# Attention and ternary feed-forward on one core: shift transposed by VectorE in four groups, lead of 14, transposed down products, ternary setup in turn 0

**Trace summary.** How to read it: one execution, slowest core, us unless ns; L and a number is a source line. 1 busy time by engine, 2 the same in 40 slices (tenths; PEclk the granted TensorE clock), 3 DMA queues, 4 the chain that set the end, 5 groups by cost and what they waited for, 6 DMA issues and landing times.

```text
span 1033.3 us, 24458 instructions
## 1 busy us (share of the span) xinstructions
PE 856.9 (83%) x9197; PEld 367.1 (36%) x9197; DVE 806.4 (78%) x1489; ACT 757.6 (73%) x1043; POOL 649.7 (63%) x1217
## 2 busy tenths in 40 slices
PE   3347888899998989998999989899989998888844
PEld 1102333343433334343434333343434343333322
DVE  2478988979797979889797979798897969794321
ACT  2204777888888888888888888888888887878742
POOL 5412547577766667676777666676767767455752
PEclk9998999999999999999999999999999999999976
DMA  3345343425134251525152342516251423300000
GB/s 99 83 96 87 84 84 84 84 56 108 47 96 82 64 114 54 109 69 94 54 108 49 98 81 63 114 54 115 63 93 53 94 55 79 49 13 23 23 4 17
DMA packets 100646, 74.92 MB, mean 73 GB/s; under 512 B 8488, under 2 KB 100392, under 8 KB 100520
## 3 DMA queue, kind: packets, MB, share of 16 engines
q1 hardware_dynamic: 100528, 73.36, 32.5%
HBM read 39.19 MB, written 34.08 MB: 71 GB/s over the span
## 4 chain that ended last, share of the span: by engine, by line
PE 59%; ACT 18%; issue 11%; DVE 5%; POOL 4%; DMA 2%; SPq 1%; POOLq 0%; ACTq 0%; DVEq 0%
PE sums L380 12%; ACT probs L591 11%; PE ring L341 10%; PE ring L355 8%; PE misc L439 6%; PE ring L365 6%; PE sums L389 5%; PE sums L384 4%; ACT xr L513 2%; DVE neg_max L682 2%; ACT a_out L513 2%; PE misc L417 2%; PE misc L412 2%; PE misc L423 1%; PE misc L451 1%
## 5 line engine op out<-in xcount | busy, mean ns | idle before, releaser
L682 DVE TENSOR_REDUCE neg_max<-ring 128x2 f32<-128x1024 f32 x512 | 619.0, 1216 | 117.1 <-PE ring L355 110.7
L591 ACT ACTIVATE probs<-ring 128x1024 f32<-128x1024 f32 x512 | 512.2, 1022 | 150.0 <-PE ring L341 146.0
L877 POOL TENSOR_SCALAR_AFFINE_SELECT diag<-probs 128x256 f32<-128x256 f32 x512 | 209.5, 410 | 285.9 <-ACT probs L591 263.9
L355 PE MATMUL ring<-k_rows,q_rows 48*128 48x512 bf16 x1024 | 202.1, 393 | 86.3 <-ACT probs L591 70.1
L341 PE MATMUL ring<-q_rows,k_rows 50*128 50x512 bf16 x1024 | 199.1, 387 | 7.8 <-DVE neg_max L682 6.5
L380 PE MATMUL sums<-probs,v_one 128*32 128x512 f32 (+3 forms) x2048 | 192.4, 448 | 0.6 <-DVE sums_t L734 0.3
L389 PE MATMUL sums<-probs,v_one 128*32 128x128 f32 (+2 forms) x1536 | 118.3, 380 | 0.0
L355 PEld LDWEIGHTS ring<-k_rows,q_rows 48*128 48x128 bf16 x1024 | 50.1, 95 | 155.3 <-ACT probs L591 115.5
L384 PE MATMUL sums<-diag,v_only 128*32 128x128 f32 x2048 | 103.4, 274 | 1.3 <-POOL diag L877 1.3
L341 PEld LDWEIGHTS ring<-q_rows,k_rows 50*128 50x128 bf16 x1024 | 49.1, 93 | 154.6 <-issue 104.0
L384 PEld LDWEIGHTS sums<-diag,v_only 128*32 128x32 f32 x2048 | 65.3, 110 | 77.1 <-issue 45.3
(11 more groups left out here) (116 smaller groups left out, 1016.4 us busy)
## 6 DMA issues: line engine op xcount, KB each, us to landing
part_dram<-parts SPq DMA_DIRECT2D x192, 128.0 KB, 2.4
q_rows<-part_dram SPq DMA_DIRECT2D x32, 384.0 KB, 5.9
k_rows<-part_dram SPq DMA_DIRECT2D x32, 384.0 KB, 10.0
x_in<-in_L_attn_embedded_dram SPq DMA_DIRECT2D x16, 256.0 KB, 3.1
xn_dram<-xn SPq DMA_DIRECT2D x16, 256.0 KB, 2.4
xn_res<-xn_dram SPq DMA_DIRECT2D x16, 256.0 KB, 2.9
x_res<-in_L_attn_embedded_dram SPq DMA_DIRECT2D x16, 256.0 KB, 2.9
out_dram<-o_sb SPq DMA_DIRECT2D x16, 256.0 KB, 2.3
```

The costliest lines, as they stand in the source:

```text
L355: last = nc.tensor.matmul(ring_of("max", b, u)[:, hp, :], q_rows[b % 2][r:r + ROWS, pair, qt * P:(qt + 1) * P], k_rows[b % 2][r:r + ROWS, ...
L591: nc.scalar.activation(probs[s % RING][:, :, :], ring_of("score", b, s)[:, :, :], ACT.Exp, scale=INV_SQRT_S).then_inc(sm["exp_done"], 1)
L682: nc.vector.tensor_reduce(neg_max[:, 2 * (u // T):2 * (u // T) + 2, u % T], ring_of("max", b, u)[:, :, :], AX_X, ALU.max, negate=True).the ...
L877: nc.gpsimd.affine_select(out=diag[s % RING][:, :, :], in_=probs[s % RING][:, :, kt * P:(kt + 1) * P], compare_op=ALU.is_ge, fill=0.0, bas ...
```

**Timings so far.**

| | before |
|---|---|
| time, median of 3 runs | 1033.24 us (1032.93 to 1037.15) |
| the profiled execution's own time | 1035.03 us |
| span of its profile | 1033.3 us |
| TensorE matmuls busy | 856.9 us (83%) |
| VectorE busy | 806.4 us (78%) |
| ScalarE busy | 757.6 us (73%) |
| GpSimd busy | 649.7 us (63%) |
| chain that ended last | PE 59%, ACT 18%, issue 11%, DVE 5%, POOL 4% |
| row maxima (L682, VectorE) | 512 x 1216 ns |
| exp (L591, ScalarE) | 512 x 1022 ns |
| down products (L439) | 512 matmul instructions, 72.5 us |
| up products (L365) | 128 matmul instructions, 66.3 us |
| copy of t out of PSUM (L586, ScalarE) | 16 x 586 ns |
| copy of the shift out of PSUM (L562, ScalarE) | 32 x 255 ns |
| transpose of the sums (L734, VectorE, 128x512 f32) | 32 x 717 ns |
| TensorE busy in 500 to 560 us | 54.69 of 60 us |
| VectorE busy in 500 to 560 us | 51.95 of 60 us |

**Reference program.**

```python
def block(x):                                   # x: (16, 512, 128)
    e = norm(x)
    q, k, v = (heads(e @ W.T + b) for W, b in ((Wq, bq), (Wk, bk), (Wv, bv)))   # 16 heads of 8
    p = softmax(q @ k.T / sqrt(512), axis=-1)
    p = p * triu(ones(512, 512))                # mask after the softmax
    a = norm(e + p @ v) * gamma + beta
    x = x + norm(a)
    h = gelu(ternary_linear(norm(x), w_up))     # 128 -> 512, exact gelu
    return x + norm(ternary_linear(h, w_down))  # 512 -> 128

def ternary_linear(x, w):
    alpha = mean(abs(w))
    w_t = sign(w) * (abs(w) > 0.5 * alpha)
    return (x / (rms(x) + 1e-8)) @ w_t.T
```

**Patch.**

- The split shift goes through VectorE's own 32x32 block transpose, in four groups of 8 units and not two of 16, and no more through TensorE and ScalarE. Four stores and two loads per group carry it to the rows.
- LEAD is 14 and not 24; the rows are loaded at -30 and not -32, in batch 0 the q rows at -54 and the k rows at -44.
- The down products are computed transposed, four matmuls of 512 columns for each batch and not sixteen of 128. VectorE transposes the 32x32 blocks out of PSUM, and 16 transfers put them in place in `t_sb`. The copy by ScalarE goes.
- Three of the sixteen sum steps of a turn are divided between two slots (`HALVED`).
- The ternary weights are made in slots 2 to 19 of turn 0 and not in slot -56, through `misc`; the zeroing of the value tiles moves from slot -56 to -78.
- `x1` is kept in `z`, and the output in `t_sb`.

```diff
-LEAD = 24
+LEAD = 14
-SETUP = -56
+HALVED = (2, 10, 26)
...
+            def rows_in(b, which):
+                wait(sp, sm["parts_stored"], 12 * DMA * (b + 1) if b else 6 * DMA * (which + 1))
...
             def shift_out(b, g):
-                wait(sp, sm["shift_copied"], 2 * b + g + 1)
-                wait(sp, sm["shift_loaded"], 4 * DMA * b + 2 * DMA * (g - 1))
-                sp.dma_start(shift_dram[g].rearrange("c h (t q) -> (c h t) q", t=T),
-                             shiftT[g][:, :]).then_inc(sm["shift_stored"], DMA)
-                wait(sp, sm["shift_stored"], 2 * DMA * b + DMA * (g + 1))
+                wait(sp, sm["shift_turned"], 4 * b + g + 1)
+                wait(sp, sm["shift_loaded"], 8 * DMA * b + 2 * DMA * (g - 3))
+                for a in range(4):
+                    sp.dma_start(shift_dram[g].rearrange("c h (t a i) -> (c h t) a i", t=T, a=4)[:, a, :],
+                                 shift_b[g][32 * a:32 * a + 32, :]).then_inc(sm["shift_stored"], DMA)
+                wait(sp, sm["shift_stored"], 16 * DMA * b + 4 * DMA * (g + 1))
                 for hp in range(2):
                     r = TILE * hp + ROWS
-                    sp.dma_start(q_rows[b % 2][r:r + 2, 4 * g:4 * g + 4, :],
+                    sp.dma_start(q_rows[b % 2][r:r + 2, 2 * g:2 * g + 2, :],
...
+            def t_move(b):
+                wait(sp, sm["t_turned"], b + 1)
+                wait(sp, sm["stored"], DMA * b)
+                for a in range(4):
+                    for c in range(4):
+                        sp.dma_start(t_sb[32 * c:32 * c + 32, :, 32 * a:32 * a + 32],
+                                     t_b[32 * a:32 * a + 32, :, c, :]).then_inc(sm["t_moved"], DMA)
...
-                if due(n, -32) is not None:
-                    rows_in(due(n, -32))
-                if due(n, -6) is not None:
-                    shift_out(due(n, -6), 0)
-                if due(n, 10) is not None:
-                    shift_out(due(n, 10), 1)
+                if due(n, -54) == 0:
+                    rows_in(0, 0)
+                if due(n, -44) == 0:
+                    rows_in(0, 1)
+                for g, at in enumerate((-7, 1, 9, 17)):
+                    if due(n, at) is not None:
+                        shift_out(due(n, at), g)
+                if due(n, -30) is not None and due(n, -30) > 0:
+                    rows_in(due(n, -30), 0)
+                    rows_in(due(n, -30), 1)
...
+                if due(n, 82) is not None:
+                    t_move(due(n, 82))
...
-                if s % 16 == 0:
-                    wait(pe, sm["shift_loaded"], 4 * DMA * b + 2 * DMA * (s // 16 + 1))
+                if s % 8 == 0:
+                    wait(pe, sm["shift_loaded"], 8 * DMA * b + 2 * DMA * (s // 8 + 1))
...
-            def down(b, t):
-                if t == 0:
-                    take_misc(sm["t_copied"], b + 1)
-                    wait(pe, sm["gelu_done"], 2 * b + 2)
+            def down(b, f):
+                if f == 0:
+                    take_misc(sm["t_turned"], b + 1)
                     if b == 0:
                         pe.wait_ge(sm["down_centred"], 1)
-                for f in range(FT):
-                    last = nc.tensor.matmul(misc_t[:, t, :], hT[:, f, t * P:(t + 1) * P], downT[:, f, :],
-                                            start=f == 0, stop=f == FT - 1)
-                if t == T - 1:
+                wait(pe, sm["gelu_done"], 2 * b + 1 + f // 2)
+                last = nc.tensor.matmul(misc[:, :], downT[:, f, :], hT[:, f, :], start=f == 0, stop=f == FT - 1)
+                if f == FT - 1:
                     last.then_inc(sm["t_ready"], 1)
...
-                if step_at(n) and step_at(n)[2] == 1:
-                    sum_step(step_at(n)[0], step_at(n)[1])
+                if step_at(n):
+                    b, w, half = step_at(n)
+                    if (n - half) % UNITS in HALVED:
+                        sum_step(b, w, half)
+                    elif half == 1:
+                        sum_step(b, w, 0)
+                        sum_step(b, w, 1)
...
+                if n == 4:
+                    setup_sums()
+                for k, at in enumerate((12, 16)):
+                    if n == at:
+                        setup_turn(k)
...
+            def turn_shift(b, g):
+                wait(dve, sm["shift_lo"], 4 * b + g + 1)
+                wait(dve, sm["shift_stored"], 16 * DMA * b + 4 * DMA * (g - 3))
+                nc.vector.transpose(shift_b[g][:, :], shift[g][:, :, :, :].rearrange("p c h t -> p (c h t)")
+                                    ).then_inc(sm["shift_turned"], 1)
...
+            def turn_t(b):
+                wait(dve, sm["t_ready"], b + 1)
+                wait(dve, sm["t_moved"], 16 * DMA * b)
+                nc.vector.transpose(t_b[:, :, :, :].rearrange("p t a i -> p (t a i)"), misc[:, :]
+                                    ).then_inc(sm["t_turned"], 1)
...
-                if due(n, -9) is not None:
-                    split_shift(due(n, -9), 0)
-                if due(n, 7) is not None:
-                    split_shift(due(n, 7), 1)
+                for g, at in enumerate((-7, 1, 9, 17)):
+                    if due(n, at) is not None:
+                        split_shift(due(n, at), g)
+                        turn_shift(due(n, at), g)
...
+                if due(n, 82) is not None:
+                    turn_t(due(n, 82))
                 if due(n, 86) is not None:
                     square_sums(due(n, 86))
-                for half, at in enumerate((86, 89)):
-                    if due(n, at) is not None:
-                        wait(dve, sm["t_copied"], due(n, at) + 1)
+                for half, at in enumerate((87, 89)):
+                    if due(n, at) is not None:
+                        wait(dve, sm["t_moved"], 16 * DMA * (due(n, at) + 1))
                         statistics("d", t_sb, half)
...
-                if n == SETUP:
-                    setup_ff()
-                if n == 0:
+                if n == 2:
+                    setup_abs()
+                if n == 5:
+                    setup_threshold()
+                for k, at in enumerate((6, 12)):
+                    if n == at:
+                        setup_compare(k)
+                    if n == at + 1:
+                        setup_sign(k)
+                    if n == at + 2:
+                        setup_difference(k)
+                    if n == at + 3:
+                        setup_ternary(k)
+                if n == 19:
                     centre_down()
```

More of the change, by code:

```diff
@@ L136, in build @@
         neg_max = sb("neg_max", [P, H, T])
-        shift = [sb(f"shift{g}", [P, 2, H // 2, T], BF16) for g in range(2)]
-        shiftT = [sb(f"shiftT{g}", [2 * (H // 2) * T, P], BF16) for g in range(2)]
+        shift = [sb(f"shift{g}", [P, 2, 4, T], BF16) for g in range(4)]
+        shift_b = [sb(f"shift_b{g}", [P, 32], BF16) for g in range(4)]
         probs = [sb(f"probs{n}", [P, 2, S]) for n in range(RING)]
@@ L234, in parts_out @@
                                  parts[:, part, which, :]).then_inc(sm["parts_stored"], DMA)
[L236 to L243, removed]
@@ L245, in shift_out @@
-            def shift_out(b, g):
-                wait(sp, sm["shift_copied"], 2 * b + g + 1)
-                wait(sp, sm["shift_loaded"], 4 * DMA * b + 2 * DMA * (g - 1))
-                sp.dma_start(shift_dram[g].rearrange("c h (t q) -> (c h t) q", t=T),
-                             shiftT[g][:, :]).then_inc(sm["shift_stored"], DMA)
-                wait(sp, sm["shift_stored"], 2 * DMA * b + DMA * (g + 1))
+            def rows_in(b, which):
+                wait(sp, sm["parts_stored"], 12 * DMA * (b + 1) if b else 6 * DMA * (which + 1))
+                if which == 0:
+                    wait(sp, sm["scoresT_ready"], UNITS * (b - 1))
+                rows = (q_rows, k_rows)[which]
+                for hp in range(2):
+                    sp.dma_start(rows[b % 2][TILE * hp:TILE * hp + ROWS, :, :],
+                                 part_dram[which].rearrange("(r hp) k q -> hp k r q", hp=2)[hp]
+                                 ).then_inc(sm["rows_loaded"], DMA)
@@ L318, in _, with setup_sums, setup_turn @@
             last.then_inc(sm["w_transposed"], 1)
-            def setup_ff():
-                pe.wait_ge(sm["ones_made"], 1)
+            def setup_sums():
+                take_misc(sm["thr_done"], 1)
                 pe.wait_ge(sm["abs_done"], 1)
-                nc.tensor.matmul(sums[:, 0:2], ones[:, :], ff_abs[:, 0, :], start=True, stop=True
+                nc.tensor.matmul(misc[:, 0:2], ones[:, :], ff_abs[:, 0, :], start=True, stop=True
                                  ).then_inc(sm["abs_summed"], 1)
[L325 to L329, removed]
+            def setup_turn(n):
+                take_misc(sm["ffT_copied"], n + 1)
+                pe.wait_ge(sm["ternary_done"], n + 1)
+                for t in range(FT):
```

(80 more changed lines are left out.)

63 lines of the change are left out of this document (15 added, 48 removed).

**Predicted.** No one engine was taken as full in mid-run, VectorE nearest, the chain alternating between TensorE and exp. 1033 - 18 + 7 - 12 + 3 - 15 + 8 = 1006 us, given as 1010 us, range 982 to 1045 us.

**After the run.** New time over old: 1.1115, so slower.

The changed kernel takes 1149.31 us (1147.98 to 1151.95), the kernel before 1033.58 us in the same comparison (1032.93 to 1037.15). The ratio is 1.1115, with a 95% interval of 1.1081 to 1.1149: 11% slower, against a forecast of 1010 us.

A forecast was written before the change was run, and what follows sets the result against it.

The forecast's parts named there:

- A late t stops VectorE, but only by 1.5 us a turn: Each turn: VectorE reads t about 9 us after its transpose, stalls for the moves and loses 1.5 of 2.5 us.
- The queue as a cost only to t: SyncE's queue, each turn: sixteen t moves need 8 to 10 us and land some 2 us later; the sum counts VectorE's stall.
- No term for the clock: Whole run: the forecast's sum had no figure for a change in TensorE's granted clock.
- The rest of the change gains 2.5 us a turn: Each turn: fewer ScalarE copies and three divided steps gain 2.5 us together; net 1 us in 15 turns, 15 us.
- The setup costs 7 us in the first turn, and the lead 3 us near the end: Turn 0: ternary setup competes with row maxima, 7 us; near the end, maxima join slots of scores, 3 us.
- The start gains 18 us from the setup and the early rows and 12 us from the lead: Start: setup moved away, some 14 us; early q rows, about 4 us; ten slots of only maxima go, 12 us.
- The down products hardly shrink: Each turn: the down products take 4 x 1.09 us and were to hardly shrink.
- The end loses 8 us: End: the last batch waits for the sixteen t moves in the open, 8 us.
- The strongest way to a slower kernel, near 1058 us: Late t moves stop VectorE 4 us every turn, the queue delays shift rows, turns grow 2.5 us; slower had chance 0.16.

**Why the prediction was wrong.**

The kernel went from 1033.58 us to 1149.31 us, where 1010 us was forecast. The main cause is the sixteen small transfers that put the transposed t in place in every batch. SyncE needs about 0.6 us to issue each, with some issues longer (up to 2.0 us): 10.2 to 11.9 us for a batch, 11.45 us in the middle turn read. Its queue has no such room. With the t part put back and all else of the change kept, the kernel took 1039.33 us; with the t part alone on the kernel before, 1133.81 us; with eight transfers instead of sixteen and the same bytes (which leaves t in the wrong order), 1064.8 us, and 1065.75 us when the eight had the small pieces of the sixteen. So it is the number of issues.

They cost in two ways, and taking one away uncovers the other.

- VectorE waits for t. It was transposed at 605.9 us in the turn read, VectorE came to its statistics at 613.6 us, and the last transfer landed at 620.3 us: a wait of 6.7 us, in which no row maximum runs and TensorE stops as well, and 118.0 us over the run. With the statistics six slots later this wait fell to 20.0 us, and the time only to 1104.73 us: TensorE now waited 35.2 us for the shift, where it had waited 5.0 us.
- The filled queue delays what stands behind it: the parts, the rows, and the shift that the scores need. Sixteen such transfers whose data nobody reads, added to the kernel with t put back, took it from 1039.33 to 1087.74 us, and TensorE's wait for the shift from 13.1 to 36.7 us. Issued eight slots later, behind other transfers, the real ones still left 1089.97 us, with 30.0 us of waits for the shift and 34.3 us of waits for t.

Point by point:

- *A late t stops VectorE, but only by 1.5 us a turn.* This is the step that failed. The mechanism was named; the size was 6.7 us in the turn read, 5.9 to 7.5 us in all turns but the last three. The terms were 8 to 10 us of issuing and some 2 us of landing, against 9 us until VectorE reads, which leaves 1 to 3 us; the shift group ahead was named and had no figure. Measured, the first move was issued 1.7 us after the transpose, behind the shift group; the issuing took 11.45 us; the last move landed 1.3 us after that; and VectorE read after 7.7 us and not 9. 1.7 + 11.45 + 1.3 - 7.7 gives the 6.7 us. The stores of the parts before had 3.78 us for six, 0.63 us each, so 10 us for sixteen was the figure to take, and not the lower end. The landing was sized rightly: 1.9 us at the median, counted from the start of the issue. The Trainium skill, in "DMA: Bandwidth & Descriptors", section "Anatomy of one DMA", gives a fixed cost of about 2 us for a transfer started from GpSimd, most of it completion. The 1.9 us here, for transfers started from SyncE, are near that figure; how they divide no run shows.
- *The queue as a cost only to t.* The sum counted the queue where t waits for it. What stands behind the moves was put at nothing there, and stood only in the forecast's way to a slower kernel. Measured by itself, sixteen transfers in the queue that nothing reads cost 48 us.
- *No term for the clock.* After the wait of 6.7 us TensorE ran 9 us at a granted clock of 0.51, its lower level; over the span the clock was 0.904 instead of 0.981. With t put back it was 0.971, and 1.00 in the middle turn. What this clock cost was not measured by itself.
- *The rest of the change gains 2.5 us a turn.* Wrong in sign. The forecast names 2 us of added VectorE work against it, but its sum takes only the 1.5 us of the stall off the 2.5 us; with both off, a turn would have grown by 1 us, and the sum would have been 1036 us. With t put back the turn read took 58.9 us against 56.9 us before, and the others 57.5 to 61.0 us. In the turn read the third shift group stood in the queue behind the stores of the q parts, and these behind the landing of the k rows. With the group ahead of the stores each middle turn took 57.5 us and the kernel 1025.13 us, 0.85% faster than before. VectorE's busy time in a turn rose from 49.4 to 51.9 us, and its row maxima had 13.8% of that turn's chain, after none before. The middle is still 16.6 us longer than before: 7.4 us of it fall in the first turn, 2.5 us in the scores of the last batch, and most of the rest is the 0.6 us in each middle turn. How the 0.6 us divide among the edits that are left, the added work and the shorter lead among them, was not separated.
- *The setup costs 7 us in the first turn, and the lead 3 us near the end.* Both agree with the 7.4 us and 2.5 us just given, but other edits act in the same stretches, so that this is no measurement of the two terms.
- *The start gains 18 us from the setup and the early rows and 12 us from the lead.* Right in the sum: the first exp came 27.9 us earlier. How that divides between the two was not measured.
- *The down products hardly shrink.* Right: 70.2 us after 72.5 us.
- *The end loses 8 us.* It lost 15.3 us, since VectorE waits for the moves twice behind the last exp, 9.5 us for the last batch but one and 10.0 us for the last; with t put back the end lost nothing.
- *The strongest way to a slower kernel, near 1058 us.* It was the right way, at a fifth of the loss: it took 4 us of stall and a delayed shift, and reckoned a turn 2.5 us longer, where the turn read after was 64.6 us long, 7.7 us more.

**What to carry to other kernels.**

Before adding transfers to an engine's queue, write down that queue for a whole turn: number of issues times the measured time of one (0.6 us here, for 16 KB as for 32 KB), plus each wait inside it. The sum has to fit between what stands before and what stands behind, and reading the result later moves the wait without making room in the queue. The order counts too: one group of transfers moved ahead of stores that had to wait took 14 us off the kernel with t put back. One copy by an engine (0.59 us for t before, with the products in their old form) was cheaper here than sixteen small transfers, even though that engine was 73% busy. And where the terms of a forecast give a wait, leave it in the sum: here a wait of the engine that empties the ring of PSUM buffers also stopped those who fill it.

**What the runs showed of the hardware.**

- One issue on SyncE took 0.60 us for a transfer of 16 KB in 128-byte pieces, 0.60 us for 32 KB in 256-byte pieces, and 0.61 us for 32 KB in 128-byte pieces. The landing came 1.9, 1.9 and 2.0 us after the start of the issue. Between two such issues lay 0.04 us, and about one in fourteen took over 0.7 us, up to 2.0 us.
- Sixteen transfers a batch whose data no engine waits for cost 48 us; TensorE's wait for the shift, queued behind them, grew by 23.6 us. How the other half came about was not separated.
- One wait of VectorE for 6.7 us, with TensorE busy for 39% of the time (2.72 of 7 us), was followed by 9 us at a granted clock of 0.51.
